# Transposed expert rows kept in pairs of groups, and both quads of a bank evicted side by side in the last column parts

### What does this kernel compute?

```python
grouped = x.reshape(B, g, t, d)
logits = jnp.einsum('bgtd,des->bgtes', grouped, controller) + tie
perm = (logits == jnp.max(logits, axis=-3, keepdims=True)).astype(x.dtype)
dispatched = jnp.einsum('bgtd,bgtes->bgesd', grouped, perm)
inner = jax.nn.relu(jnp.einsum('bgesd,desf->bgesf', dispatched, f1) + bias)
intermediate = jnp.einsum('bgesf,esfd->bgesd', inner, f2)
out = jnp.einsum('bgesd,bgtes->bgtd', intermediate, perm)
```

### Which lines change?

`rows` is laid out as (pair of groups, D, group of the pair) instead of (D, group), in the same memory. A matmul of the combine reads columns two words apart instead of 32, and a transpose writes runs of two words, 2 x 512 words apart, instead of one run of 512. The ScalarE eviction of two quads goes through its elements column by column with both quads side by side, instead of quad by quad; source and destination places are the same.

```diff
-        rows = wide[:].rearrange("p (d g) -> p d g", d=D)
+        rows = wide[:].rearrange("p (h d e) -> p h d e", d=D, e=2)
...
                     mm = nc.tensor.matmul(out[g * TG:(g + 1) * TG, 0:HALF], pick[:, group * TG:(group + 1) * TG],
-                                          rows[:, half_of(half), group], start=True, stop=True)
+                                          rows[:, group // 2, half_of(half), group % 2], start=True, stop=True)
...
-                    nc.vector.transpose(rows[:, at:at + PIECE, :],
+                    nc.vector.transpose(rows[:, :, at:at + PIECE, :].rearrange("p h d e -> p d h e"),
                                         y[part][:, i * PIECE:(i + 1) * PIECE, :]
                                         ).then_inc(rows_ready, 1)
...
-                nc.scalar.copy(y[part][:, :, q:q + some].rearrange("p n q -> p q n"),
-                               ps_d[u % 3][:, 0:WIDTHS[0]].rearrange("p (q n) -> p q n", q=some)
+                nc.scalar.copy(y[part][:, :, q:q + some],
+                               ps_d[u % 3][:, 0:WIDTHS[0]].rearrange("p (q n) -> p n q", q=some)
                                ).then_inc(d_free[u % 3], 1)
```

### What did one profiled run look like?

The page is one execution under the profiler, slowest core; times in us unless marked ns, Lnnn a source line. Parts: engine busy times, 40 slices in busy tenths (PEclk is TensorE's granted clock), DMA queues, the critical chain, the costliest instruction groups (busy, mean ns, idle before and its releaser), DMA issues. The chain is left out here.

```text
span 522.5 us, 8877 instructions; the slowest of 8 cores (516.7 to 522.5 us)
## 1 busy us (share of the span) xinstructions
PE 463.3 (89%) x2968; PEld 337.9 (65%) x2968; DVE 314.7 (60%) x688; ACT 318.4 (61%) x898; POOL 93.9 (18%) x90
## 2 busy tenths in 40 slices
PE   4869999988989999997859698899799589999998
PEld 3658885747565666865346477777676457998932
DVE  3645478677777778786556325555433754445972
ACT  2424558696869678976578736554632256887910
POOL 1510100010001000001245323333300532000000
PEclk9669999999999999999967999998899799999999
DMA  7449803862677083400152731000000202866122
GB/s 203 138 107 222 204 16 74 192 179 62 140 203 158 16 216 99 104 3 0 17 188 60 224 88 75 2 0 2 2 0 10 92 1 89 260 174 195 50 71 93
DMA packets 41692, 52.63 MB, mean 101 GB/s; under 512 B 5695, under 2 KB 25279, under 8 KB 41647
## 3 DMA queue, kind: packets, MB, share of 16 engines
q1 hardware_dynamic: 39343, 49.96, 36.2%
q10 hardware_dynamic: 2304, 2.10, 1.2%
HBM read 33.17 MB, written 2.10 MB: 67 GB/s over the span
## 5 line engine op out<-in xcount | busy, mean ns | idle before, releaser
L620 ACT ACTIVATE sa_prob<-sa_prob,sa_top 128x512 f32<-128x512 f32 x128 | 92.1, 721 | 49.6 <-DVE sa_top L532 48.4
L532 DVE CUSTOM_DVE_ANT_0 sa_prob<-sa_ps_s,sa_bias 128x512 f32<-128x512 f32 x128 | 85.5, 686 | 21.7 <-PE sa_ps_s L344 12.1
L354 PEld LDWEIGHTS sa_ps_t<-shared_ident,sa_prob 128*128 128x128 f32 x512 | 59.8, 140 | 37.2 <-ACT sa_prob L620 26.7
L354 PE MATMUL sa_ps_t<-shared_ident,sa_prob 128*128 128x128 f32 x512 | 77.9, 276 | 2.6 <-ACT shared_y L470 2.5
L1083 ACT ACTIVATE ca_prob<-ca_ps_s,ca_ntop 128x120 f32<-128x120 f32 x128 | 44.3, 360 | 41.3 <-DVE ca_ntop L1009 40.2
L344 PE MATMUL sa_ps_s<-sa_stack 128*128 128x512 f32 x128 | 60.4, 474 | 1.4 <-DVE sa_top L532 1.4
L470 DVE COPY shared_y<-sa_ps_t 128x512 f32<-128x512 f32 x62 | 42.7, 689 | 17.9 <-PE sa_ps_t L354 17.6
L936 PE MATMUL ca_ps_m<-ca_fc_split,ca_oT 128*128 128x512 f32 x192 | 49.3, 414 | 1.6 <-ACT shared_y L1069 1.6
L844 POOL TENSOR_TENSOR ca_prob<-ca_prob,ca_rtotal 128x480 f32<-128x480 f32 x32 | 35.3, 1106 | 70.1 <-DVE ca_rtotal L1015 70.1
L318 PE MATMUL sa_ps_m<-early_xT_high,sa_w_parts 128*128 128x512 f32 x128 | 41.9, 409 | 6.5 <-DVE sa_split L505 5.0
L936 PEld LDWEIGHTS ca_ps_m<-ca_fc_split,ca_oT 128*128 128x128 f32 x192 | 37.2, 197 | 11.9 <-ACT shared_y L1069 1.9
(11 more groups left out here) (136 smaller groups left out, 833.8 us busy)
## 6 DMA issues: line engine op xcount, KB each, us to landing
sa_stack<-sa_split SPq DMA_DIRECT2D x128, 128.0 KB, 2.4
sa_bias<-in_skewed SPq DMA_DIRECT2D x16, 448.0 KB, 7.7
late_f<-in_f SPq DMA_DIRECT2D x48, 128.0 KB, 3.2
shared_y<-in_f SPq DMA_DIRECT2D x24, 256.0 KB, 3.9
late_f<-in_f SPq DMA_DIRECT2D x16, 256.0 KB, 6.1
ca_fc<-in_fc SPq DMA_DIRECT2D x1, 2048.0 KB, 10.6
out<-tokens ACTq DMA_DIRECT2D x16, 128.0 KB, 1.7
tokens<-in_x SPq DMA_DIRECT2D x4, 256.0 KB, 3.8
```

The source lines that it names most:

```text
L354: tr = nc.tensor.transpose(ps_t[m % 3][:, t * P:(t + 1) * P], prob[:, h % PROBS, t, j * P:(j + 1) * P], ident[:])
L532: nc.vector.tensor_tensor_reduce(prob[:, hh % PROBS, t, :], ps_s[n % 3][:], bias[:, h % BIASES, off:off + L], -1.0, -LOWEST, ALU.add, ALU.min,
L620: nc.scalar.activation(tile, tile, ACT.Exp, bias=top[:, n % (2 * T):n % (2 * T) + 1], scale=-1.0, accum_out=total[:, cc, t, a:a + 1]).then ...
```

### What were the times without the change?

| | us |
|---|---|
| median of 2 runs | 525.18 (525.07 to 525.28) |
| the profiled execution's own time | 524.46 |
| its span, slowest core | 522.5 |
| spans of all cores | 516.7 to 522.5 |
| PE busy | 463.3 (89%) |
| ACT busy | 318.4 (61%) |
| DVE busy | 314.7 (60%) |

### What was predicted before the run?

The prediction took TensorE's combine reads to bound the kernel's end. Its terms, -1.5 (lower half), -6.2 (upper half), -0.5 (evictions) and +0.3 (stores), made about -7.9 us: 517.3 us, range 513.8 to 521.5.

### Faster or slower?

Run time went down by 1.8%.

| | before | after |
|---|---|---|
| median, us | 524.28 (10 runs) | 515.04 (11 runs) |
| ratio, 95% interval | | 0.9817 (0.9797 to 0.9836) |
| profiled execution's own time | 524.46 | 514.78 |
| span of its slowest core | 522.5 | 513.0 |

The account below looks back on a forecast made before the run.

Parts of the forecast that it names:

- the stores: At the end of the kernel: stores come closer together as the combine gets faster, costing +0.3 us.
- The main cause: In the combine at the kernel's end: TensorE's reads of words 128 bytes apart bound it, 171 ns a pass.
- The price of the spacing: Combine banks 8 to 15: at 8 bytes nearly all of it goes, 1.37 to 0.6 us a bank, -6.2 us.
- two hits on a 16-byte line being enough: TensorE's combine reads: two hits on a line suffice for full speed, and words 8 bytes apart give two.
- The lower half: Combine banks 0 to 7: VectorE becomes the limit, a transpose (0.70) and an add (0.42) a bank, -1.5 us.
- The evictions: ScalarE's two-quad evictions before the combine: writing adjacent word pairs is faster, but TensorE is as full, -0.5 us at most.
- The way it could have ended slower: VectorE's 32 transposes: 1.0 us instead of 0.63 adds 12 us, ending at 529; slower by over 2% 0.04.

### Why the prediction came close, and which of its terms missed

The prediction was 517.3 us, -7.9, within 2%; measured were 515.0 us and, by the ratio, -9.6 us. That the two are so close is in part luck: three terms of the sum were together 3.2 us too small, and the fourth, the stores, missed by 1.6 us the other way.

**The main cause was named rightly.** It was that TensorE's 128 combine passes, 256 columns each (eight to a bank; the first 8 banks are the lower half, the others the upper), bound the end of the kernel, and that the 128 bytes between the words they stream were what made them dear. With the pair layout of the rows alone the kernel took 515.88 us (ratio 0.9839, 0.9816 to 0.9861), 8.4 of the 9.6 us; with the new eviction order alone 523.14 us (0.9982, 0.9960 to 1.0003). The combine's TensorE time fell from 21.9 to 8.7 us, that is from 171 to 68 ns a pass including the pace that VectorE sets.

**The price of the spacing was mis-sized.** The prediction took it from the attention matmuls, 131 ns for 512 adjacent columns, and put a bank at 0.6 us. In the upper half 64 passes took 3.83 us, 60 ns each and 0.48 us a bank, and VectorE's adds, 0.45 us apart, set that pace. That gave -7.1 us where the sum had -6.2. The attention matmuls are no dearer: they run in bursts of eight, as in this row of the kernel before (start us, us, engine, line).

```profile
84.76 1.06 PE L371 MATMUL sa_ps_m<-shared_y,cross_xn 128*32 128x512 f32 x8
```

The second four start 0.45 us after the first, and the rest of the 1.06 us is their way from start to end, 0.6 us, which busy time divided by 8 counts in. Where 32 of them run on end, four start every 0.43 us, 54 ns for 256 columns. The combine's passes cost the same 54 ns with adjacent words, where each group is kept by itself.

The prediction also cited the Trainium skill (Advanced Engine Details and Errata, SBUF Cachelines) for two hits on a 16-byte line being enough. At 8 bytes the trace agrees: adjacent words took 379 ns from start to end of a pass, pairs 385. But one access to a line has no single price here: with the words 16 bytes apart, one to a line (groups kept in fours), a pass cost 117 ns, and at 128 bytes, also one to a line, 171. So the measured ladder for 8, 16 and 128 bytes is 60 ns (57 where the adds don't hold TensorE back), 117 and 171.

**The lower half was mis-sized.** I put VectorE, the new limit, at a transpose of 0.70 and an add of 0.42, 1.12 us a bank. The chain of waits of the kernel after shows 0.70 + 0.23 = 0.93, since a transpose starts before the add ahead of it has ended. The timeline before had this too, in the starts, 0.34 us apart:

```profile
500.99 0.42 DVE L1507 TENSOR_TENSOR tokens<-tokens,ff_ps_f 128x256 f32<-128x256 f32 x1 [0.33 <-PE ff_ps_f L1401]
501.33 0.70 DVE L1494 STREAM_TRANSPOSE ff_wide<-shared_y 128x512 f32<-128x512 f32 x1
```

So the half took 7.9 us and not 11.0: -3.1, where the sum had -1.5.

**The evictions were mis-sized.** The step was that TensorE is as full as ScalarE there, so that faster copies bring at most 0.5 us. TensorE was full only because it kept pace with ScalarE: with copies of 391 ns instead of 611 its 128 passes of this stage went from 15.8 to 14.6 us, and the stage lost 1.2 where the sum had -0.5; with the new eviction order alone, the way from the first of these evictions to the last add took 35.8 or 35.9 us on every core instead of 37.1 or 37.2. When two engines that hand banks to each other both look full, one paces the other, and neither row says how fast the other could go.

**The stores were mis-sized.** The sum had +0.3 for stores that come closer together. It was +1.9: 2.5 us from the last add to the end became 4.4. Eight stores of 128 KB now come 0.45 us apart, and on every core one of their issues took 1.1 to 2.1 us instead of 0.34, on core 4 with the DMA engines almost idle for a microsecond (2 and 10 GB/s). With the stores 0.92 us apart, in the kernel that keeps the groups in fours, the end was again 2.5 or 2.6 us behind the last add. With every second store on another engine's queue it was still 3.8 to 4.3 us, so it isn't one queue's backlog. What does it was not found. This term and the three above, -1.2 - 3.1 - 7.1 + 1.9 = -9.5 us, account for the result.

**The way it could have ended slower was real, but not for pairs.** It was that transposes that write spread words would take 1.0 us each. With pairs a transpose still took 0.62 us (19.8/32). With single words written 2 KB apart it took 0.93 us, and that kernel ran 526.16 us, ratio 1.0012 (0.9992 to 1.0032): the transposes gave back 9.5 us, and TensorE, whose clock then fell on all eight cores, another 1.6. So two words is where the reader's price is gone and the writer's has not begun, and four words, at 517.22 us (0.9861), already cost the reader.

### What carries over to other kernels?

A layout between a writer and a reader has two prices; look for the smallest run of adjacent words at which the writer is at full rate, and the largest spacing at which the reader is, before choosing either's ideal. When the bound engine is sped up by 2.5 times, size the next limits (the adder's true period, the stores) by their starts in the timeline rather than by summed durations. And stores that were hidden between banks can become the end once the banks come faster: 2.5 us behind the last add at 0.92 us or more apart, 3.9 to 4.7 at 0.45.

### What did the runs show of the hardware that was not expected?

TensorE's clock. After the change two of eight cores, 5 and 6, ran part of the upper half at the lower level of 1.2 GHz. Core 6, columns as above:

```profile
503.20:504.90 1.70, 1.70 (x16) 0.79 (x20) 0.67 (x2) 0.00 (x0) 0.00 (x0) 0.50 0.45 154
504.90:506.70 1.80, 1.80 (x24) 0.88 (x20) 0.84 (x2) 0.00 (x0) 0.00 (x0) 0.61 0.31 108
506.70:508.60 1.90, 1.78 (x32) 0.74 (x24) 1.73 (x5) 0.00 (x0) 0.00 (x0) 1.00 0.56 178
```

Before, TensorE was never idle here and its clock was 1.00 to the end. Now it was idle 1.8 us just ahead of this stretch, waiting for the last transpose, and 0.2 to 0.3 us ahead of each of five banks of the lower half; the passes at 0.50 took up to 637 ns from start to end, and the two cores were 1.4 to 1.5 us longer up to the last add (27.1 and 27.2 against 25.7). With single-word rows, where TensorE was idle 6.6 us and later 2.25, all eight cores had passes of 636 ns. And where TensorE stayed busy through the combine, in the kernel before, with the new eviction order alone and with the groups in fours, all eight cores stayed at 1.00. So idle time fits as what brings the clock down. It doesn't decide alone: the six other cores of the changed kernel were idle as long and stayed at 1.00.

ScalarE's copies. The new order reads the bank in steps of 512 bytes from word to word and writes runs of two words; it took 391 ns where reading in order and writing single words 128 bytes apart took 611. The reads became more spread and the copy still got faster, so the single-word writes are what cost; the spread reads of PSUM showed no price beside them.
